# A graph layer: wider row batches, paired variances, and work moved between two stages

## The edit

- Start stage: 28 batches of 8 tiles instead of 17 (`EARLY` 34 to 56 groups), 4 feature chunks in a slot instead of 8 (`EACH`), and the fold of the edge statistics in slot 25 instead of 13. The table of sources is no longer written to memory in natural order and read back; both tables are turned on chip by 32 small matmuls with 0/1 matrices (`pick`), which VectorE makes.
- Mean stage: a step is 8 groups instead of 4. Row batches have 8 tiles instead of 4, two batches in 8 groups instead of six; 44 groups of edge rows are left instead of 66.
- Variances and factors are made for two groups at once; ScalarE normalises and TensorE turns a group two groups after VectorE made its x1 (`BACK = 2`), and the products follow three groups after.

```diff
-EARLY = 34
-LATE = 3
-FOLD_SLOT = 13
+EARLY = 56
+FOLD_SLOT = 25
...
-    PART, EACH = 4, 8
+    PART, EACH = 4, 4
...
-                sp.dma_start(nat_d[:, :], v.dst_line[:, 0:EPAD].rearrange("a (r c) -> (a r) c", c=4 * P)).then_inc(nat_in, 16)
...
-                sp.dma_start(v.src_nat.rearrange("(g p k) -> p g k", p=P, k=T), sg.rearrange("p (g k) -> p g k", k=T)
-                             ).then_inc(ordered, 16)
-                sp.wait_ge(ordered, 16)
-                sp.dma_start(nat_s[:, :], v.src_nat.rearrange("(r c) -> r c", c=4 * P)).then_inc(nat_in, 16)
...
+                        for k in range(T):
+                            dve.tensor_scalar(pick[:, k, :], column[:, :], float(k), None, ALU.is_equal)
+                        dve.tensor_copy(src4[:, :], sg).then_inc(pick_ready, 1)
...
-                        for c in range(4):
-                            pe.transpose(ps_d[:, c * R4:(c + 1) * R4], nat_df[:, c * P:(c + 1) * P], v.ident[0:R4, 0:R4])
-                            m = pe.transpose(ps_s[:, c * R4:(c + 1) * R4], nat_sf[:, c * P:(c + 1) * P], v.ident[0:R4, 0:R4])
-                        m.then_inc(turned, 1)
+                        for out_, values in ((ps_d, dst4), (ps_s, src4[:, :])):
+                            for q in range(Q):
+                                rows = slice(32 * q, 32 * q + 32)
+                                for k in range(T):
+                                    m = pe.matmul(out_[:, q * EDGE_GROUPS:(q + 1) * EDGE_GROUPS], pick[rows, k, :],
+                                                  values[rows, :].rearrange("p (g k) -> p k g", k=T)[:, k, :],
+                                                  start=k == 0, stop=k == T - 1)
+                                m.then_inc(turned, 1)
...
-    U = 4
+    U = 8
...
+    LATE = 2
+    BT = 2 * T
+    ROW_STEPS = (EDGE_GROUPS - EARLY) // (2 * LATE)
+    BACK = 2
...
+                def variances(i, u):
+
+                    k = (U // H) * i + u // H
+                    m = [mom[:, ring(u), j, :] for j in range(8)]
+                    wait(dve, stats_chain, 4 * k + 2)
...
                         make_x1(i, u)
-                        factors(i, u)
-                        if rows and u < LATE:
-                            row_stats(i, u)
+                        if u % H:
+                            variances(i, u)
+                        if rows and u in (0, 4):
+                            row_stats(i, u // 4)
                         if after(i, u, 2):
                             one_hot(*after(i, u, 2))
-                        if rows and u < LATE:
-                            row_factors(i, u)
+                        if u % H:
+                            factors(i, u)
+                        if rows and u in (0, 4):
+                            row_factors(i, u // 4)
...
-                        if before(i, u):
-                            products(*before(i, u))
+                        if before(i, u, BACK + 1):
+                            products(*before(i, u, BACK + 1))
                         if after(i, u):
                             aggregate(*after(i, u))
-                        if before(i, u):
-                            gram(*before(i, u))
-                        turn_rows(i, u)
+                        if before(i, u, BACK + 1):
+                            gram(*before(i, u, BACK + 1))
+                        if before(i, u, BACK):
+                            turn_rows(*before(i, u, BACK))
...
-                        g = number(i, u)
-                        wait(act, var_ready, g + 1)
-                        act.activation(mom[:, u % H, 7, :], mom[:, u % H, 6, :], ACT.Sqrt, bias=v.eps[:, :]).then_inc(std_ready, 1)
-                        if before(i, u):
-                            outputs(*before(i, u))
-                        norm(i, u)
-                        if rows and u < LATE:
-                            row_root(i, u)
-                        turned(i, u)
-                        if rows and u < LATE:
-                            row_relu(i, u)
+                        if before(i, u, BACK + 1):
+                            outputs(*before(i, u, BACK + 1))
+                        if before(i, u, BACK):
+                            norm(*before(i, u, BACK))
+                        if u % H:
+                            root(i, u)
+                        if rows and u in (0, 4):
+                            row_root(i, u // 4)
+                        if before(i, u, BACK):
+                            turned(*before(i, u, BACK))
+                        if rows and u in (0, 4):
+                            row_relu(i, u // 4)
```

More of the change, by code:

```diff
@@ L187, in start_phase @@
     STEPS2 = NT // (B2 * PER2)
-    R4 = EPAD // (4 * P)
+    Q = P // T // 8
+    assert Q == T and 8 * T * Q == P
     BT, RB, SLOTS_A = 2 * T, 3, EARLY // 2
-    PART, EACH = 4, 8
+    PART, EACH = 4, 4
     LOADS = NCHUNK // PART
@@ L227, in start_phase @@
         assert o + 2 * ALLBINS <= NWIN * C
-        nat_s, nat_d = sb("nat_s", [R4, 4 * P], I32), sb("nat_d", [R4, 4 * P], I32)
-        nat_sf, nat_df = sb("nat_sf", [R4, 4 * P]), sb("nat_df", [R4, 4 * P])
+        src4 = sb("src4", [P, NT])
+        pick = sb("pick", [P, T, P])
+        column = sb("column", [P, P])
         one2, bound2, over2 = (sb(k, [1, ALLBINS]) for k in ("one2", "bound2", "over2"))
@@ L240, in start_phase @@
         loaded, chain, hot, crossed, moved, summed = (sem(n) for n in ("loaded", "chain", "hot", "crossed", "moved", "summed"))
-        ordered, nat_in, nat_ready, turned, hot2, summed2, crossed2, moved2 = (sem(n) for n in (
-            "ordered", "nat_in", "nat_ready", "turned", "hot2", "summed2", "crossed2", "moved2"))
+        columns, pick_ready, turned, hot2, summed2, crossed2, moved2 = (sem(n) for n in (
+            "columns", "pick_ready", "turned", "hot2", "summed2", "crossed2", "moved2"))
         e_mm, e_relu, e_stat, fold, e_std, c_sum, c_row, put = (sem(n) for n in (
@@ L279, in _ @@
                     load_attr(q)
-                sp.wait_ge(loaded, 64)
-                sp.dma_start(v.src_nat.rearrange("(g p k) -> p g k", p=P, k=T), sg.rearrange("p (g k) -> p g k", k=T)
-                             ).then_inc(ordered, 16)
-                sp.wait_ge(ordered, 16)
-                sp.dma_start(nat_s[:, :], v.src_nat.rearrange("(r c) -> r c", c=4 * P)).then_inc(nat_in, 16)
-                for q in range(RB, 10):
+                for q in range(RB, 7):
                     load_attr(q)
@@ L292, in _ @@
                                  cross[k * HI:(k + 1) * HI, k * LO:(k + 1) * LO]).then_inc(moved, 16)
-                for q in range(10, 13):
+                for q in range(7, 9):
                     load_attr(q)
@@ L298, in _ @@
                                  cross2[k * HI2:(k + 1) * HI2, k * LO:(k + 1) * LO]).then_inc(moved2, 16)
-                for q in range(13, LOADS):
+                for q in range(9, LOADS):
                     load_attr(q)
@@ L311, in _ @@
                 pool.memset(v.ident[:, :], 0.0).then_inc(ids, 1)
+                pool.iota(column[:, :], [[1, P]], base=0, channel_multiplier=-T,
+                          allow_small_or_imprecise_dtypes=True).then_inc(columns, 1)
                 pool.wait_ge(loaded, 64)
@@ L421, in _ @@
                         compare(oh_lo2, lo2f, LO, 0, NT // 2)
-                        dve.wait_ge(nat_in, 32)
-                        dve.tensor_copy(nat_df[:, :], nat_d[:, :])
-                        dve.tensor_copy(nat_sf[:, :], nat_s[:, :]).then_inc(nat_ready, 1)
+                        dve.wait_ge(columns, 1)
+                        for q in range(1, Q):
+                            rows = column[32 * q:32 * q + 32, :]
+                            op = dve.tensor_scalar(rows, rows, float(q * P), None, ALU.add)
+                        link(op)
+                        for k in range(T):
+                            dve.tensor_scalar(pick[:, k, :], column[:, :], float(k), None, ALU.is_equal)
+                        dve.tensor_copy(src4[:, :], sg).then_inc(pick_ready, 1)
                     elif s == 3:
@@ L431, in _ @@
                     elif s == 5:
-                        dve.wait_ge(turned, 1)
-                        dve.tensor_copy(v.dst_f.rearrange("p (r c) -> p c r", c=4), ps_d[:, 0:NT].rearrange("p (c r) -> p c r", c=4))
-                        dve.tensor_scalar(v.src3.rearrange("p (r c) -> p c r", c=4), ps_s[:, 0:NT].rearrange("p (c r) -> p c r", c=4),
+                        dve.wait_ge(turned, 2 * Q)
+                        dve.tensor_copy(v.dst_f.rearrange("p (g q) -> p q g", q=Q), ps_d[:, 0:NT].rearrange("p (q g) -> p q g", q=Q))
+                        dve.tensor_scalar(v.src3.rearrange("p (g q) -> p q g", q=Q), ps_s[:, 0:NT].rearrange("p (q g) -> p q g", q=Q),
                                           3.0, None, ALU.mult)
@@ L532, in _ @@
                         pe.wait_ge(hot, 2)
+                        pe.wait_ge(ids, 6)
```

(150 more changed lines are left out.)

7 lines of the change are left out of this document (3 added, 4 removed).

## What the kernel has to compute

```python
h = relu(layernorm(x))                    # per node row
sums = segment_sum(h[src], dst, N)        # over edges
deg = segment_sum(ones, dst, N)
x1 = x + sums / maximum(deg, 1)[:, None]  # first layer
h = relu(layernorm(x1))
node_feat = bn(relu(h @ W_node + b_node))         # second layer
edge_feat = bn(relu(edge_attr @ W_edge + b_edge)) # bn: over all rows
message = bn(relu(concat(h[src], h[dst], edge_feat) @ W_msg + b_msg))
out = x1 + segment_sum(message, dst, N) + node_feat
```

## Baseline

| | |
|---|---|
| time, median of 3 runs | 1847.32 us (1843.09 to 1857.29) |
| the profiled execution, its own time | 1857.3 us |
| its span | 1855.8 us |
| mean granted TensorE clock | 0.882 |
| TensorE busy | 1475.4 us (80%) |
| VectorE busy | 1197.2 us (65%) |
| ScalarE busy | 947.3 us (51%) |
| GpSimd busy | 847.8 us (46%) |

### Profiler output for the unedited kernel

The page is one execution under the profiler, slowest core; times in us unless marked ns, Lnnn a source line. Parts: engine busy times, 40 slices in busy tenths (PEclk is TensorE's granted clock), DMA queues, the critical chain, the costliest instruction groups (busy, mean ns, idle before and its releaser), DMA issues. The chain is left out here.

```text
span 1855.8 us, 39689 instructions
## 1 busy us (share of the span) xinstructions
PE 1475.4 (80%) x8932; PEld 1116.1 (60%) x8932; DVE 1197.2 (65%) x4365; ACT 947.3 (51%) x2319; POOL 847.8 (46%) x809
## 2 busy tenths in 40 slices
PE   0798861887787777887788599899899999997793
PEld 0333211666676666666666377677777777776793
DVE  3863863878878878777866255566666666665451
ACT  0353552666656666666655145556556566555000
POOL 7653455444443444434400466566666666650000
PEclk9955555899979999889989578999999999989897
DMA  9121224666666666666764288899899999997999
GB/s 51 41 54 29 56 71 111 192 185 201 197 171 202 190 197 200 195 178 190 191 171 142 65 179 199 197 214 211 204 212 213 211 207 213 212 204 149 283 360 268
DMA packets 520407, 325.42 MB, mean 175 GB/s; under 512 B 387804, under 2 KB 489180, under 8 KB 520337
## 3 DMA queue, kind: packets, MB, share of 16 engines
q1 hardware_dynamic: 377070, 217.03, 46.3%
q10 hardware_dynamic: 117826, 68.51, 13.2%
q0 software_dynamic: 25440, 39.13, 11.1%
HBM read 184.29 MB, written 140.19 MB: 175 GB/s over the span
## 5 line engine op out<-in xcount | busy, mean ns | idle before, releaser
L1908 POOL DMA_INDIRECT gotmq<-pqy_tab,shared x395 | 403.1, 1020 | 336.8 <-DMA edge_rows<-gotmq 134.9
L1516 POOL DMA_INDIRECT gotmp<-in_x,src4mp x264 | 280.8, 1064 | 355.5 <-DMA edge_rows<-gotmp 279.1
L1666 PE MATMUL ps_omp<-w_cat,htmp 97*128 97x288 f32 x784 | 240.6, 455 | 68.5 <-ACT htmp L1719 68.5
L1666 PEld LDWEIGHTS ps_omp<-w_cat,htmp 97*128 97x128 f32 x784 | 153.9, 206 | 132.6 <-ACT htmp L1719 74.4
L1647 PEld LDWEIGHTS ps_aggmp<-ermp,hotmp 96*128 96x128 f32 x1568 | 204.9, 204 | 47.2 <-issue 34.3
L1647 PE MATMUL ps_aggmp<-ermp,hotmp 96*128 96x97 f32 x1568 | 202.2, 285 | 34.2 <-DVE hotmp L1572 34.1
L2058 PE MATMUL ps_qmq<-qmq,hot_tmq 128*128 128x128 f32 x1264 | 188.2, 293 | 40.7 <-ACT hot_tmq L2120 36.3
L317 POOL DMA_INDIRECT gots<-in_x,x x136 | 160.2, 1178 | 131.0 <-DMA edge_rows<-gots 88.1
L2058 PEld LDWEIGHTS ps_qmq<-qmq,hot_tmq 128*128 128x128 f32 x1264 | 157.8, 196 | 103.2 <-ACT hot_tmq L2120 89.4
L1974 DVE TENSOR_TENSOR accmq<-accmq,sqmq 128x384 f32<-128x384 f32 x158 | 88.2, 558 | 122.2 <-ACT sqmq L2132 120.8
L2107 ACT ACTIVATE efmq<-ps_efmq,cols 96x384 f32<-96x384 f32 (+1 forms) x158 | 82.0, 519 | 164.4 <-PE ps_efmq L2030 164.4
(11 more groups left out here) (196 smaller groups left out, 2557.5 us busy)
## 6 DMA issues: line engine op xcount, KB each, us to landing
pqy_tab<-pqymp SPq DMA_DIRECT2D x98, 576.0 KB, 3.6
ermq<-edge_rows SPq DMA_DIRECT2D x632, 49.0 KB
ermp<-edge_rows SPq DMA_DIRECT2D x392, 73.5 KB
st_tab<-s_tmq ACTq DMA_DIRECT2D x79, 280.0 KB
s_tfin<-st_tab SPq DMA_DIRECT2D x79, 280.0 KB, 5.5
edge_rows<-gotmq ACTq DMA_DIRECT2D x79, 245.0 KB, 5.5
qmq<-pqy_tab SPq DMA_DIRECT2D x79, 240.0 KB
ymq<-pqy_tab SPq DMA_DIRECT2D x78, 240.0 KB
```

Of the source, the lines that this page charges most:

```text
L1516: pool.indirect_dma_start(got[:, c, k, 0:C], None, v.x[:, :], bass.IndirectOffsetOnAxis(ap=src4[:, tile:tile + 1], axis=0)).then_inc(gathe ...
L1666: m = pe.matmul(ps_o[:, w * 512:w * 512 + 3 * C], ht[:, u % H, w * P:(w + 1) * P], v.w_cat[:, :], start=True, stop=True)
L1908: pool.indirect_dma_start(got[:, j % R, k, 0:C], None, p_rows[:, :], bass.IndirectOffsetOnAxis(ap=v.src3[:, c:c + 1], axis=0)).then_inc(ga ...
```

## Expected

It took GpSimd's gathers to set the start stage and the TensorE-ScalarE handover of groups the mean stage. 40 - 5 - 53 + 6 = -12 us gave 1835 us, within 1792 to 1870.

## Timing with the edit

New time over old: 1.0188, so slower.

The kernel after took 1879.42 us (median of four runs, 1878.60 to 1892.92), beside 1845.62 us for the kernel before (four runs, 1843.09 to 1857.29). The ratio is 1.0188, with a 95% interval of 1.0124 to 1.0251: about 34 us slower. The profiled execution of the kernel before was its slowest of the four (1857.3 us, span 1855.8 us), so the two profiled spans, 1855.8 and 1878.3 us, are only 22.5 us apart.

The account below looks back on a forecast made before the run.

Parts of the forecast that it names:

- The sum is 40 - 5 - 53 + 6 = -12 us: Whole kernel: start stage +40 and -5 us, mean stage -53 and +6 us, together 12 us faster.
- eleven batches of gathers more (+128): Start stage, GpSimd: batches go from 17 to 28, each of eight gathers 11.6 us, so 128 us more.
- the waits for stores closed (-88): Start stage: features spread four to a slot should mostly close the gathers' 88 us of waits for stores.
- less for the tables (-5): Start stage: turning the tables on chip takes a write of tiny pieces and a read off the early DMA, -5 us.
- 0.6 us less for each of 88 groups with row batches: Mean stage: groups that carry rows fall from about 7.1 to 6.5 us, 88 x 0.6 = -53 us.
- 6 us for a longer pipeline to fill and drain: Mean stage: two more groups of pipeline to fill and drain cost +6 us.
- The strongest way to the other side: Start stage keeps half its store waits because three buffers are too few, adding 44 us; kernel ends near 1880 us.

## Looking back

### Why the prediction was wrong

**Main cause.** The kernel after is slower because its code for SyncE, the engine that issues the loads, grew by the mean stage's steps of 8 groups and so moved the loop of the untouched message stage to a place where SyncE fetches the loop's code anew at every jump back; by the distance of the fetches, the loop there lies over one instruction block more. From the jump to the next instruction it takes 2.5 to 4.1 us instead of 0.3 us, and an iteration of the loop 52.2 us instead of 48.2 us. With 64 idle instructions (waits for a semaphore long set) put ahead on SyncE and nothing else changed, the kernel after took 0.9986 times the time of the kernel before (0.9943 to 1.0028) instead of 1.0188; with 76 of them the kernel before, without any of the change, took 1.0290 times its own time. 8 such instructions in the kernel after took nothing of the loss away (1.0255), and 40 in the kernel before did no harm (0.9987).

The Trainium skill, "Runtime: NRT & Kernel Launch", section "Instruction fetch mechanics", says that a taken branch to a target outside the current window forces a fetch before execution can go on, and that most engines' instruction memory is 32 KiB, refilled in blocks of 16 KiB. The first part agrees with the trace (2.5 to 4.1 us at each jump). On the block size the trace decides: the packets that fall on SyncE's jumps have 8 KB (30 packets, 0.25 MB in 300 us), and inside an iteration they come about 126 traced instructions apart.

**How a few microseconds of SyncE become 4 us an iteration.** SyncE issues the loads of edge rows, q and y for the next groups. When it stands still, those loads go out late, VectorE waits for rows, and TensorE runs dry behind it. The waits of the message stage before (1030 to 1728 us: engine, tile and line, what it waited for, us, times, longest):

```profile
...
POOL gotmq L1908 <- DMA edge_rows<-gotmq: 134.9, 72, 5.1
...
DVE relmq L1949 <- DMA ermq<-edge_rows: 88.1, 47, 4.3
...
ACT ermq L2126 <- DVE ermq L1967: 39.4, 32, 3.2
...
```

and after (1025 to 1750 us):

```profile
...
POOL gotmq L1945 <- DMA edge_rows<-gotmq: 159.2, 66, 8.5
...
DVE relmq L1986 <- DMA ermq<-edge_rows: 106.1, 45, 5.7
...
ACT ermq L2163 <- DVE ermq L2004: 58.8, 34, 4.8
...
DVE ymq L2016 <- DMA ymq<-pqy_tab: 11.0, 10, 2.2
PE ps_qmq L2095 <- DMA qmq<-pqy_tab: 9.9, 9, 2.1
...
```

VectorE waits 18 us longer for edge rows (relmq), and two waits have appeared, VectorE's for y (ymq, 11.0 us) and TensorE's for q (qmq, 9.9 us); before, these two had together about 1 us of idle time. In windows of 5 us behind one stall (SyncE stood from 1272.9 to 1276.9 us) the kernel after shows this (busy us and instructions of TensorE, its weight loads, VectorE, ScalarE and GpSimd; granted clock, DMA share, GB/s):

```profile
...
1280.00:1285.00 5.00, 4.33 (x31) 3.52 (x32) 2.73 (x6) 2.23 (x6) 3.09 (x3) 1.00 0.93 205
1285.00:1290.00 5.00, 2.39 (x16) 1.63 (x14) 1.34 (x5) 0.70 (x2) 2.90 (x3) 1.00 0.87 185
1290.00:1295.00 5.00, 4.66 (x23) 3.93 (x23) 3.46 (x8) 3.39 (x10) 1.97 (x3) 0.66 0.66 137
...
```

TensorE falls to 2.39 us of 5, and behind it the granted clock is 0.66 over 5 us, part of them at 1.2 in place of 2.4 GHz. Such dips come about once an iteration, and they are an effect: with the 64 instructions the granted clock over the loop is 1.00 again, instead of 0.95, and with 76 of them the kernel before, which had 1.00, falls to 0.95.

The stage lost 26.3 us in the two profiles, though nine iterations at 4.0 us make 36 us. The rest is in the profile of before, which lost time outside these nine iterations: from the stage's first gather to SyncE's first jump back it took 8.3 us longer, with two windows of 25 us at granted clocks of 0.73 and 0.80 where the kernel after had 1.00, and from the last jump to the stage's end 1.5 us longer. 36.1 - 8.3 - 1.5 = 26.3 us.

**"The sum is 40 - 5 - 53 + 6 = -12 us", from the start and mean stages alone.** For these two stages it was nearly right: they end 4.6 us earlier, and with the loop put back in place the kernel takes the time of the kernel before (0.9986). So the change by itself neither won nor lost anything measurable: what the mean stage gained, the start stage lost. The step that failed is that the sum held every other stage constant, at 0 us, for no other reason than that the change acts on two stages. The message stage's code was the same, but its place in SyncE's stream was not, and its nine iterations grew by 36 us.

**Start stage, forecast +40 - 5 = +35 us, measured +51.8 us.** The forecast was eleven batches of gathers more (+128), the waits for stores closed (-88), and less for the tables (-5). The mechanism was right: the stage runs at the gathers' pace, and the store waits went from 88.1 to 20.8 us. The size was off: the gain of 88 us was taken whole, and 67.3 us came; eleven batches cost 119.5 us in place of 128. Which part of the change closed the waits was not tried alone. The two terms make +52.2 us, so the 5 us for the tables don't show in the sum; what turning them on chip gave by itself was not measured.

**Mean stage, forecast -53 + 6 = -47 us, measured -56.4 us.** The forecast was 0.6 us less for each of 88 groups with row batches, and 6 us for a longer pipeline to fill and drain. SyncE's rounds through this stage show the first term: most rounds of four groups took 27.8 to 29.0 us before (7.0 to 7.2 us a group), and a round of eight groups with row batches takes 51.1 us after (6.4 us a group), so the 0.6 us came out. What was not foreseen is the clock: two rounds of the profile before took 33.6 us, with the granted clock at 0.50 for some 20 us each, which makes about 11 us of the 56.4. Such rounds are in the other two profiles of the kernel before too (with 40 and with 76 instructions more), and in none of the three of the kernel after. ScalarE's wait for variances (38.4 us in 28 groups) went to nothing, and its outputs wait for TensorE's products instead (12.8 us in 28 groups before, 56.4 us in 32 after): the freed time became idle time of ScalarE at another place.

**"The strongest way to the other side", 1880 us.** It said that half of the start stage's store waits would stay. The time came out as it said, but by luck: the store waits fell to 20.8 us, not to half of 88, and the two stages together end earlier than before.

### What to carry to other kernels

A change that alters the number of instructions ahead of a loop on an engine can change what that loop costs. Here the engine was SyncE, which only issues transfers; on the others it was not tried. When an untouched stage gets slower, compare its iterations, the time from the jump back to the next instruction, and the packets on the instruction queues before looking for contention or clock; and try some idle instructions ahead of the loop before judging the change itself. A loop that lies just over the edge of a block can be shifted, as here, or perhaps made shorter, which was not tried.

### What the runs showed of the hardware

- The instructions that SyncE's loop fetched came in packets of 8 KB on queue 14; the page of the kernel before also has 22 packets of 0.36 MB in all, 16 KB each, on queue 8. A loop of 279 traced instructions ran without fetches of its own where it lay as in the kernel before, and fetched five packets an iteration where it lay as in the kernel after. The last two fetches of an iteration come some 126 instructions apart, and the last one moved from 276 to 268 instructions in when 8 were added ahead. That the loop has three blocks in the one place and four in the other is worked out from this, not seen directly.
- The same refetch cost 4.0 us an iteration in the kernel after (52.2 to 48.2), and 5.8 us in the kernel before with 76 instructions more (54.0 to 48.2), with gaps that were little longer (3.49 to 4.30 us beside 2.49 to 4.13). Why an iteration loses more than the gap, and more there, stays open.
